# Block-diagonal phi factor moved from GpSimd to VectorE, and the sums over k of out0 moved behind the last sums of the softmax

## The chip, the cores and the metric

The kernel runs on one core of a Trainium2 chip. The metric is device time in microseconds (us) of one execution. A core has TensorE (PE; its weight loads are shown apart as PEld), VectorE (DVE), ScalarE (ACT), GpSimd (POOL) and the sync engine (SP), whose queue issues nearly all DMAs here. Each engine runs its own instructions in the order in which they were written; semaphores are the only order between engines.

## The reference, cut to what matters

512 examples with 40 embedding rows of 32 numbers go through two "CIN" layers and a small tower:

```python
for wq, wk, wv, cw in params:                    # two layers
    x0_wk, x0_wv, xi_wq = inputs * wk, inputs * wv, res * wq
    phi = einsum('bfk,bgk->bkfg', x0_wk, xi_wq)  # an outer product for every b, k
    alpha = softmax(phi, axis=2)                 # over f
    x = alpha * transpose(x0_wv, (0, 2, 1))[:, :, :, None]
    res = einsum('bkc,cj->bjk', x.reshape(Bb, Kk, -1), cw[0])   # 200 outputs
    outs.append(res)
z = concatenate(outs, axis=1).sum(axis=-1)       # sum over k
```

The tower (three small matrix products) follows on `z`. Layer 0 has g = f = 40, layer 1 has g = 200.

## The kernel before, in words

Four examples (a quad, 4 x 32 = 128 partitions of b and k) are one unit; there are 128 quads, and a software pipeline of **turns** runs them. In turn t the engines work on several quads at once: layer 0 of quads t+2 to t+5, phi and exp of layer 1 of quad t, normalising and summing of quad t-1, and one contraction step of an earlier chunk of 32 quads (from turn 34 on). Every engine has a function `turn` that writes out its order for one turn; hardware loops run two turns per pass. Turns 2 to 21, 34 to 53 and 66 to 85 also gather embeddings of the next chunk (two indirect DMAs on GpSimd a turn); they are called **gather turns** here, the others **plain turns**.

What one turn does, as far as the change touches it:

- GpSimd: `make_abc` (L394, L395; waits for the DMA of `er`), `make_phi0` (L446, layer 0's phi into `x0`; waits until PE has turned the `x0` of that buffer), `make_w` (L402: `a_m = a_s - a_max`; L408: `wphi = a_m * mask`, a block-diagonal factor of 1280 columns), `make_as` (L416), `make_vsel` (L424), `add_pair` (L431; waits for the second exp of the turn), the gathers (L380), `scale_x0` (L436, L439), which ends layer 0's softmax of quad t+3.
- PE: `z0_of` (L780, out0 of the turn before summed over k with four short matmuls), `turn_x0` (L790, 13 transposes of `x0`; waits for `scale_x0` of the turn before), `turn_step` (L803), the last sums of the softmax (`sums_of`, L819), `phi_of` round 0 (L838), `contract` (L851), `spread_rec` (L874), then phi rounds 1 to 4 with other products between them (`out0_of` L863, `sums_of`, `xsum_of` L886 and L891). A phi round writes all of `pF`; so each round waits for the exp of the round before.
- ScalarE: `keep_z0` (L639, the k-sums out of PSUM), `keep_x0T` (L647, L651) and `keep_step` (L658) out of PSUM, `exp_0` (L692, layer 0's exp), then `exp_1` (L664) after each phi round, with `copy_rec` (L676, twice) and `split_c` (L682) behind the third, `keep_out0` (L670), `keep_xsum` (L688).
- VectorE: `rec_1` (L527), `add_z1` (L533), `norm` 0 and 1 (L542), `sum_0`, `rec_0` (L513, L520), `ends0` (L564, L565), `max_a` (L556), `norm` 2 and 3, `make_c` (L550), `low`, `guard0`, `shift0` (L569, L576, L583).
- SP's queue, in a turn's order: step block, `r_rows` store, step weights, `rec_bc` loads, `ea` load, `c_rows` stores (wait for `make_c`), `er` load, `u` load (waits for those stores), `x_scratch` store.

PSUM: `pR` has two banks, for the spread or copied reciprocals; its free columns in bank 0 hold two small tiles of layer 0 (`m0`, `low0`).

Of the kernel before, what the change touches and what calls it, by code (L numbers as in the profile page):

```python
# [5 lines left out]
ALU = mybir.AluOpType  # L6
# [3 lines left out]
AX_X = mybir.AxisListType.X  # L10

P = 128
B, F, K, G = 512, 40, 32, 200
NB = P // K
QUADS = B // NB
KH, KL = 2, 16
# [18 lines left out]
def counts(n):  # L35

    return not isinstance(n, int) or n > 0


def live(t):  # L40

    return not isinstance(t, int) or 0 <= t < QUADS


def last_quad(t):
    return isinstance(t, int) and t == QUADS - 1
# [32 lines left out]
def cin_tower(nc, ids, tables, dense, wa, wq1, wd, cw0, cw1, w1, b1, w2, b2, w3, consts, x_scratch, out):  # L79
    with ExitStack() as ctx:  # L80
        def sb(name, shape, dt=F32):
            return ctx.enter_context(nc.sbuf_tensor(name, shape, dt))
# [7 lines left out]
        def dram(name, shape):  # L90
# [10 lines left out]
        ident = cst[:, 0:P]  # L101
        delta = cst[:, P:P + K]
        quad = cst[:, P + K:P + K + NB]
        mask = sb("mask", [P, KL])
        mask8 = sb("mask8", [P, F8])
        sgn = sb("sgn", [P, 1])
        sel = sb("sel", [P, KH, K])
# [12 lines left out]
        er = sb("er", [P, F])  # L120
        ea = sb("ea", [P, KH * F])
        abc = sb("abc", [P, 2, 3, F])
        a_s = sb("a_s", [P, KH * F])
        a_max = sb("a_max", [P, KH])
        a_m = sb("a_m", [P, KH * F])
        ends = sb("ends", [P, 2])
        wphi = sb("wphi", [P, 2, KH * F * KL])
        vsel = sb("vsel", [P, 2, NB * (KH * Q * K + 1)])
# [42 lines left out]
        pZ1 = pO[:, 256:256 + G]  # L171
        m0 = pR[:, 0, 2 * G:2 * G + F]
        low0 = pR[:, 0, 2 * G + F:2 * G + 2 * F]

        names = """loaded_idx cw0_turned cw1_turned loaded loaded_top fetched zeroed const_step
            ekf_kept e2_kept rows_stored e_turned e_kept er_loaded ea_loaded abc_made as_made amax_made am_made w_made
            vsel_made phi0_made guard_step phi0_shifted exp0_made sum0_made rec0_made x0_scaled x0_made
            x0_turned x0T_kept out0_made out0_kept z0_made z0_kept c_made c_stored u_loaded xphi_made
            phi_made exp_made pair_made sums_made rec_made rec_spread rec_stored rec_copied mult_made x_summed xsum_kept spilled
# [198 lines left out]
        def _(pool):  # L378
# [16 lines left out]
                pool.tensor_tensor(abc[:, u, 1:3, :], er[:].unsqueeze(1).to_broadcast([P, 2, F]),  # L395
                                   w_row[:, 2:4, :], ALU.mult).then_inc(s["abc_made"], 1)

            def make_w(t, u):
                pool.wait_ge(s["amax_made"], t + 1)
                if counts(t):  # L400
                    pool.wait_ge(s["w_made"], t)
                pool.tensor_tensor(a_m[:].rearrange("p (h f) -> p h f", h=KH), a_s[:].rearrange("p (h f) -> p h f", h=KH),  # L402
                                   a_max[:].unsqueeze(2).to_broadcast([P, KH, F]),
                                   ALU.subtract).then_inc(s["am_made"], 1)
                if counts(5 * (t - 1)):
                    pool.wait_ge(s["phi_made"], t * 5 - 5)
                pool.wait_ge(s["am_made"], t + 1)
                pool.tensor_tensor(wphi[:, u, :].rearrange("p (f k) -> p f k", k=KL),  # L408
                                   a_m[:].unsqueeze(2).to_broadcast([P, KH * F, KL]),
                                   mask[:].unsqueeze(1).to_broadcast([P, KH * F, KL]), ALU.mult).then_inc(s["w_made"], 1)  # L410

            def make_as(t):
                pool.wait_ge(s["ea_loaded"], t * 16 + 16)
                if counts(t):
                    pool.wait_ge(s["am_made"], t)
                pool.tensor_tensor(a_s[:], ea[:], ws[:].rearrange("p h f -> p (h f)"), ALU.mult).then_inc(s["as_made"], 1)  # L416

            def make_vsel(t, u):
                if counts(t - 1):
# [40 lines left out]
            def turn(t, u, fetched, chunk):  # L460
                if live(t + 4):
                    make_abc(t + 4, u)
                    make_phi0(t + 4, u)
                if live(t + 1):
                    make_w(t + 1, 1 - u)
                if live(t + 2):
                    make_as(t + 2)
                if live(t):
                    make_vsel(t, u)
                    add_pair(t, u)  # L470
                if fetched is not None:
                    fetch_some(t, u, *fetched)
                if live(t + 3):
                    scale_x0(t + 3, 1 - u)
# [9 lines left out]
        def _(dve):  # L484
# [2 lines left out]
            dve.wait_ge(s["loaded"], 16 * N_LOADS)  # L487
            k = s["const_step"]
            dve.memset(sel[:], 0.0).then_inc(k, 1)
            dve.tensor_tensor(mask[:], delta[:, 0:KL], delta[:, KL:K], ALU.add).then_inc(k, 1)  # L490
            dve.tensor_reduce(mask8[:], ident.rearrange("p (f k) -> p f k", k=KL), AX_X, ALU.add).then_inc(k, 1)
            dve.tensor_reduce(sgn[:], delta[:, 0:KL], AX_X, ALU.add).then_inc(k, 1)
            for h in range(KH):
# [1 line left out]
                                delta[:, h:K:KH].unsqueeze(1).to_broadcast([P, F8, KL])).then_inc(k, 1)  # L495
            dve.wait_ge(k, 4)
            for h in range(KH):
                dve.tensor_copy(sel[:, h, h:K:KH], mask[:]).then_inc(k, 1)
            dve.tensor_scalar(sgn[:], sgn[:], 2.0, -1.0, ALU.mult, ALU.add).then_inc(k, 1)
            half = P // 2  # L500
            for a in range(2):
# [47 lines left out]
                    dve.wait_ge(s["c_stored"], t * 32)  # L549
                dve.tensor_tensor(c1[:], pO[:, 0:G], wq1_row[:], ALU.mult).then_inc(s["c_made"], 1)  # L550

            def max_a(t):
                dve.wait_ge(s["as_made"], t + 1)
                if counts(t):
                    dve.wait_ge(s["am_made"], t)
                dve.tensor_reduce(a_max[:], a_s[:].rearrange("p (h f) -> p h f", h=KH), AX_X, ALU.max  # L556
                                  ).then_inc(s["amax_made"], 1)

            def ends0(t, u):
                dve.wait_ge(s["abc_made"], t + 1)  # L560
# [25 lines left out]
            def turn(t, u, fetched, chunk):  # L586
                step = chunk is not None and step_of(t)
                if live(t - 1):
                    rec_1(t - 1)
                if step:  # L590
                    add_z1(t, chunk)
                if live(t - 1):
                    norm(t - 1, 1 - u, 0)
                    norm(t - 1, 1 - u, 1)
                if live(t + 3):
                    sum_0(t + 3, 1 - u)
                    rec_0(t + 3)
                if live(t + 4):
                    ends0(t + 4, u)
                if live(t + 2):  # L600
                    max_a(t + 2)
                if live(t - 1):
                    norm(t - 1, 1 - u, 2)
                    norm(t - 1, 1 - u, 3)
                if live(t + 2):
                    make_c(t + 2)
                if live(t + 4):
                    low(t + 4, u)
                    guard0(t + 4, u)
                    shift0(t + 4, u)  # L610
# [13 lines left out]
        def _(act):  # L624
# [47 lines left out]
            def copy_rec(t, j):  # L672

                act.wait_ge(s["mult_made"], t * 4 + j + 1)
                act.wait_ge(rec_loaded[j], t * 16 + 16)
                nc.scalar.copy(pR[:, j, 0:KH * G], rec_bc[:, j, :]).then_inc(s["rec_copied"], 1)  # L676

# [22 lines left out]

            def turn(t, u, fetched, chunk):
                step = chunk is not None and step_of(t)
                if live(t + 1):
                    keep_z0(t + 1)
                if live(t + 2):
                    keep_x0T(t + 2, step)
                if step:
                    keep_step(t)
                if live(t + 3):
                    exp_0(t + 3, 1 - u)  # L710
                for r in range(Q):
                    if live(t):
                        exp_1(t, u, r)
                    if r == 2 and live(t - 1) and not last_quad(t - 1):
                        copy_rec(t - 1, 0)
                        copy_rec(t - 1, 1)
                    if r == 2 and live(t + 1):
                        split_c(t + 1, 1 - u)
                if live(t + 2):
                    keep_out0(t + 2)  # L720
                if fetched is not None:
                    major_some(u, *fetched)
                if live(t - 1):
                    keep_xsum(t - 1)
# [40 lines left out]
        def _(pe):  # L765
# [59 lines left out]
            def phi_of(t, u, r, step=False):  # L825
                if r == 0:
                    pe.wait_ge(s["xphi_made"], t + 1)
                    pe.wait_ge(s["w_made"], t + 1)
                    n = min(t + 3, QUADS) if isinstance(t, int) else t + 3
                    pe.wait_ge(s["x0T_kept"], n)  # L830
                    if step:
                        pe.wait_ge(s["step_kept"], t - LAG + 1)
                else:
                    pe.wait_ge(s["exp_made"], t * 5 + r)
                for h in range(KH):
                    for b in range(NB):
                        n = (h * Q + r) * P
                        ins = pe.matmul(pF[:, b, h * G:(h + 1) * G], wphi[K * b:K * b + K, u, n:n + P],  # L838
                                        xphi[K * b:K * b + K, u, h * G:(h + 1) * G], start=True, stop=True,
                                        skip_group_check=True)  # L840
                ins.then_inc(s["phi_made"], 1)
# [62 lines left out]

            def turn(t, u, fetched, chunk):
                step = chunk is not None and step_of(t)
                if live(t + 1):
                    z0_of(t + 1)
                if live(t + 2):
                    turn_x0(t + 2, u)  # L910
                if step:
                    turn_step(t)
                if live(t - 1):
                    sums_of(t - 1, 1 - u, Q - 1)
                if live(t):
                    phi_of(t, u, 0, step)
                if step:
# [165 lines left out]
```

## Time and profile before

| | us |
|---|---|
| median of 3 runs (2907.79 to 2914.09) | 2912.62 |
| the profiled execution | 2911.25 |
| its span, first to last instruction | 2909.4 |
| PE busy | 2620.9 (90%) |
| GpSimd busy | 2349.9 (81%) |
| VectorE busy | 1973.9 (68%) |
| ScalarE busy | 1700.7 (58%) |

A row of the timeline below gives the start, the time in us, the engine, the line, the operation, the tile written and read, shapes, the count of instructions merged into the row, and in brackets the idle time ahead of it with what ended it. Rows that overlap on one engine are normal: an instruction's record starts before the previous one's ends, so that distances from start to start say how long an engine is held. A `x16` row of PE is one round of 16 matmuls.

### The profile page before, as it was taken

What the parts mean: (1) busy time and instruction counts of PE and PEld (TensorE: products, weight loads), DVE (VectorE), ACT (ScalarE), POOL (GpSimd) and SP (SyncE); (2) the same over time, 40 slices, a digit from 0 to 9 for tenths busy, and PEclk for the clock granted to TensorE, in tenths of its full rate; (3) what the DMA queues carried; (4) which work ended last, traced back from release to release, by engine and by line L of the source; (5) the groups of instructions that cost most, each with busy time, mean ns of one, the idle gap of its engine ahead of it and who ended that gap; (6) DMA issues with size and microseconds to landing.
All of it is one profiled execution on the core that took longest, in us unless ns stands there. A gap on an engine that the chain in (4) does not pass through costs nothing.

```text
span 2909.4 us, 103325 instructions
## 1 busy us (share of the span) xinstructions
PE 2620.9 (90%) x42256; PEld 2067.8 (71%) x42256; DVE 1973.9 (68%) x1919; ACT 1700.7 (58%) x2243; POOL 2349.9 (81%) x1444
## 2 busy tenths in 40 slices
PE   0668989889999999999999999999999999999977
PEld 0546767667777777777777777777777777777745
DVE  1356767667777777767777677677778777777630
ACT  1346666656666666666666666665666666666521
POOL 6859999978888899988888899887888888888600
PEclk9989999999999999999999999999999999999979
DMA  3321111121222222222222222222222222222222
GB/s 89 88 61 53 51 54 52 53 64 52 56 63 69 62 75 61 71 78 68 71 71 66 68 68 64 65 67 78 75 65 70 76 63 71 71 65 73 70 81 91
DMA packets 207020, 197.02 MB, mean 68 GB/s; under 512 B 52281, under 2 KB 205497, under 8 KB 206938
## 3 DMA queue, kind: packets, MB, share of 16 engines
q1 hardware_dynamic: 201818, 193.26, 23.8%
q0 software_dynamic: 5120, 2.63, 0.6%
q8 instruction: 55, 0.90, 0.1%
q14 instruction: 27, 0.22, 0.0%
HBM read 141.48 MB, written 62.03 MB: 70 GB/s over the span
## 4 chain that ended last, share of the span: by engine, by line
PE 43%; POOL 19%; issue 11%; DVE 9%; DMA 8%; ACT 6%; SPq 4%; ACTq 0%; DVEq 0%; POOLq 0%
PE pO L863 10%; PE pF L838 9%; PE pSX L886 6%; PE pSX L819 6%; DVE ex L542 5%; PE pF L790 5%; POOL x L439 4%; POOL pair L431 4%; DMA er<-e_rows 3%; POOL x L436 3%; POOL x L446 3%; ACT ex L664 2%; POOL stage L380 2%; DVE sum L513 2%; PE pR L874 2%
## 5 line engine op out<-in xcount | busy, mean ns | idle before, releaser
L664 ACT ACTIVATE ex<-pF 128x1600 f32<-128x1600 f32 x640 | 967.3, 1511 | 659.0 <-PE pF L838 658.4
L542 DVE TENSOR_TENSOR ex<-ex,pR 128x2000 f32<-128x2000 f32 x512 | 1121.5, 2232 | 131.5 <-PE pR L874 86.5
L838 PE MATMUL pF<-xphi,wphi 32*128 32x200 f32 x10240 | 619.4, 356 | 78.2 <-ACT ex L664 56.0
L863 PE MATMUL pO<-cw_sb,x0T 124*128 124x200 f32 (+1 forms) x3328 | 634.9, 342 | 1.5 <-ACT x0T L651 1.5
L863 PEld LDWEIGHTS pO<-cw_sb,x0T 124*128 124x128 f32 (+1 forms) x3328 | 556.6, 191 | 62.5 <-issue 60.3
L838 PEld LDWEIGHTS pF<-xphi,wphi 32*128 32x128 f32 x10240 | 422.8, 185 | 236.2 <-ACT ex L664 104.1
L527 DVE RECIPROCAL rec<-pSX 128x200 f32<-128x200 f32 x128 | 180.2, 1408 | 564.6 <-PE pSX L819 564.6
L431 POOL TENSOR_TENSOR pair<-ex 128x1600 f32<-128x1600 f32 x128 | 460.4, 3597 | 23.7 <-ACT ex L664 23.7
L439 POOL TENSOR_TENSOR x<-x,abc 128x1600 f32<-128x1600 f32 x128 | 462.6, 3614 | 10.0
L886 PE MATMUL pSX<-ex,vsel 128*32 128x200 f32 x8192 | 443.6, 335 | 0.6 <-DVE ex L542 0.6
L446 POOL TENSOR_TENSOR x<-abc 128x1600 f32<-128x1600 f32 x128 | 368.4, 2878 | 51.4 <-PE pF L790 45.2
L436 POOL TENSOR_TENSOR x<-x,rec 128x1600 f32<-128x1600 f32 x128 | 369.8, 2889 | 5.7 <-DVE rec L520 4.4
L819 PE MATMUL pSX<-ex,sel 128*32 128x200 f32 x6144 | 345.6, 343 | 0.3 <-ACT xsum L688 0.3
L408 POOL TENSOR_TENSOR wphi<-a_m,mask 128x1280 f32<-128x1280 f32 x128 | 302.9, 2366 | 22.6 <-PE pF L838 4.6
L790 PE MATMUL pF<-cst,x 128*124 128x128 f32 (+1 forms) x1664 | 213.8, 281 | 88.8 <-POOL x L439 88.8
L886 PEld LDWEIGHTS pSX<-ex,vsel 128*32 128x32 f32 x8192 | 246.1, 111 | 64.0 <-DVE ex L542 0.8
L647 ACT COPY x0T<-pF 124x512 f32<-124x512 f32 x384 | 201.2, 593 | 120.1 <-PE pF L790 117.5
L790 PEld LDWEIGHTS pF<-cst,x 128*124 128x124 f32 (+1 forms) x1664 | 187.3, 144 | 94.1 <-issue 87.0
L394 POOL TENSOR_TENSOR abc<-er,w_row 128x40 f32<-128x40 f32 x128 | 34.4, 269 | 267.9 <-DMA er<-e_rows 259.0
L513 DVE TENSOR_REDUCE sum<-x 128x40 f32<-128x1600 f32 x128 | 232.1, 1813 | 23.7 <-ACT x L692 23.7
L819 PEld LDWEIGHTS pSX<-ex,sel 128*32 128x32 f32 x6144 | 162.0, 110 | 112.0 <-issue 69.5
L583 DVE TENSOR_TENSOR x<-x,pR 128x1600 f32<-128x1600 f32 x128 | 233.0, 1821 | 6.9 <-POOL x L446 2.1
(87 smaller groups left out, 2532.7 us busy)
## 6 DMA issues: line engine op xcount, KB each, us to landing
rec_bc<-r_rows SPq DMA_DIRECT2D x254, 200.0 KB
c_rows<-c SPq DMA_DIRECT2D x256, 100.0 KB
u<-c_rows SPq DMA_DIRECT2D x128, 200.0 KB, 2.4
cwq<-cw_b SPq DMA_DIRECT2D x96, 195.3 KB
x_scratch<-xsum SPq DMA_DIRECT2D x128, 125.0 KB, 2.7
xq<-x_scratch SPq DMA_DIRECT2D x96, 125.0 KB
r_rows<-rec SPq DMA_DIRECT2D x127, 50.0 KB, 1.9
ex<-cw_b SPq DMA_DIRECT2D x32, 195.3 KB
```

The lines of the kernel that those rows point to most:

```text
L408: pool.tensor_tensor(wphi[:, u, :].rearrange("p (f k) -> p f k", k=KL), a_m[:].unsqueeze(2).to_broadcast([P, KH * F, KL]), mask[:].unsquee ...
L431: pool.tensor_tensor(pair[:], ex[:, u, :, 0, :], ex[:, u, :, 1, :], ALU.add).then_inc(s["pair_made"], 1)
L436: pool.tensor_tensor(v, v, rec0[:].unsqueeze(2).to_broadcast([P, F, F]), ALU.mult).then_inc(s["x0_scaled"], 1)
L439: pool.tensor_tensor(v, v, abc[:, u, 2, :].unsqueeze(1).to_broadcast([P, F, F]), ALU.mult).then_inc(s["x0_made"], 1)
L446: pool.tensor_tensor(x0[:, u, :].rearrange("p (g f) -> p g f", f=F), abc[:, u, 1, :].unsqueeze(2).to_broadcast([P, F, F]), abc[:, u, 0, :] ...
L542: dve.tensor_tensor(ex[:, u, b, :, :], ex[:, u, b, :, :], pR[:, b % 2, 0:KH * G].unsqueeze(1).to_broadcast([P, Q, KH * G]), ALU.mult).then ...
L664: nc.scalar.activation(ex[:, u, :, r, :], pF[:, :, 0:KH * G], ACT.Exp).then_inc(s["exp_made"], 1)
L790: ins = pe.transpose(pF[0:n, ch // 4, (ch % 4) * P:(ch % 4 + 1) * P], x0[:, u, ch * ROWS0:ch * ROWS0 + n], ident)
L819: ins = pe.matmul(pS[K * b:K * b + K, :], sel[:, h, :], src, start=(r == 2 and h == 0), stop=(r == Q - 1 and h == KH - 1), skip_group_chec ...
L838: ins = pe.matmul(pF[:, b, h * G:(h + 1) * G], wphi[K * b:K * b + K, u, n:n + P], xphi[K * b:K * b + K, u, h * G:(h + 1) * G], start=True, ...
L863: ins = pe.matmul(pO[:, 0:G], x0T[0:n, ch, :], cw0_sb[0:n, ch, :], start=(ch == 0), stop=(ch == NCH - 1))
L886: pe.matmul(pX[K * c:K * c + K, 0:G], w[:, h * Q + c, :], ex[:, u, b, c, h * G:(h + 1) * G], start=False, stop=False, skip_group_check=True)
```

## The change

- `make_w` leaves GpSimd. VectorE makes `wphi` with two `scalar_tensor_tensor` instructions of 640 columns, (a_s - a_max) * mask, right behind `max_a`, which now belongs to the next quad instead of the one after it. `a_m` is gone. `a_s` gets two buffers.
- `mask` moves into free columns of `pR`'s second bank. `copy_rec(1)`, which writes that bank, waits for `w_made` of that turn and stands behind the fourth exp instead of the third.
- On PE `z0_of` moves from the head of the turn to behind the last sums, ahead of phi round 0. On ScalarE `keep_z0` moves from the head to behind `keep_x0T` and `keep_step`, ahead of `exp_0`.

```diff
-        mask = sb("mask", [P, KL])
-        a_s = sb("a_s", [P, KH * F])
+        a_s = sb("a_s", [P, 2, KH * F])
-        a_m = sb("a_m", [P, KH * F])
+        mask = pR[:, 1, 2 * G:2 * G + KL]
...
-            def make_w(t, u):
-                pool.wait_ge(s["amax_made"], t + 1)
...
-                pool.tensor_tensor(wphi[:, u, :].rearrange("p (f k) -> p f k", k=KL),
-                                   a_m[:].unsqueeze(2).to_broadcast([P, KH * F, KL]),
-                                   mask[:].unsqueeze(1).to_broadcast([P, KH * F, KL]), ALU.mult).then_inc(s["w_made"], 1)
...
-                if live(t + 1):
-                    make_w(t + 1, 1 - u)
                 if live(t + 2):
-                    make_as(t + 2)
+                    make_as(t + 2, u)
...
+            def make_w(t, u):
+                dve.wait_ge(s["amax_made"], t + 1)
+                if counts(5 * (t - 1)):
+                    dve.wait_ge(s["phi_made"], t * 5 - 5)
+                for h in range(KH):
+                    n = F * KL
+                    dve.scalar_tensor_tensor(
+                        out=wphi[:, u, h * n:(h + 1) * n].rearrange("p (f k) -> p f k", k=KL),
+                        in0=a_s[:, u, h * F:(h + 1) * F].unsqueeze(2).to_broadcast([P, F, KL]),
+                        scalar=a_max[:, h:h + 1], in1=mask.unsqueeze(1).to_broadcast([P, F, KL]),
+                        op0=ALU.subtract, op1=ALU.mult).then_inc(s["w_made"], 1)
...
-                if live(t + 2):
-                    max_a(t + 2)
+                if live(t + 1):
+                    max_a(t + 1, 1 - u)
+                    make_w(t + 1, 1 - u)
...
             def copy_rec(t, j):
                 act.wait_ge(s["mult_made"], t * 4 + j + 1)
+                if j == 1:
+                    act.wait_ge(s["w_made"], KH * min(t + 3, QUADS) if isinstance(t, int) else t * KH + 3 * KH)
...
-                if live(t + 1):
-                    keep_z0(t + 1)
                 if live(t + 2):
                     keep_x0T(t + 2, step)
                 if step:
                     keep_step(t)
+                if live(t + 1):
+                    keep_z0(t + 1)
...
-                    if r == 2 and live(t - 1) and not last_quad(t - 1):
-                        copy_rec(t - 1, 0)
-                        copy_rec(t - 1, 1)
+                    if r in (2, 3) and live(t - 1) and not last_quad(t - 1):
+                        copy_rec(t - 1, r - 2)
...
-                if live(t + 1):
-                    z0_of(t + 1)
                 if live(t + 2):
                     turn_x0(t + 2, u)
                 if step:
                     turn_step(t)
                 if live(t - 1):
                     sums_of(t - 1, 1 - u, Q - 1)
+                if live(t + 1):
+                    z0_of(t + 1)
```

## Rows read from the trace of the kernel before

**Rows 1.** Timeline of VectorE: `rec_1`, one per turn, ends of two stretches.

```profile
892.75 1.41 DVE L527 RECIPROCAL rec<-pSX 128x200 f32<-128x200 f32 x1 [4.33 <-PE pSX L819]
...
1251.49 1.41 DVE L527 RECIPROCAL rec<-pSX 128x200 f32<-128x200 f32 x1 [4.64 <-PE pSX L819]
...
2019.32 1.41 DVE L527 RECIPROCAL rec<-pSX 128x200 f32<-128x200 f32 x1 [3.59 <-PE pSX L819]
...
2699.61 1.41 DVE L527 RECIPROCAL rec<-pSX 128x200 f32<-128x200 f32 x1 [3.59 <-PE pSX L819]
```

**Rows 2.** Timeline of PE and ScalarE at the head of a plain turn.

```profile
2456.36 0.51 PE L780 MATMUL pO<-cst,out 128*100 128x4 f32 x4
...
2456.73 1.61 PE L790 MATMUL pF<-cst,x 128*124 128x128 f32 x13
...
2458.49 0.89 PE L819 MATMUL pSX<-ex,sel 128*32 128x200 f32 x16
...
2459.26 1.58 ACT L692 ACTIVATE x<-x 128x1600 f32<-128x1600 f32 x1
...
2459.55 0.96 PE L838 MATMUL pF<-xphi,wphi 32*128 32x200 f32 x16 [0.17 <-ACT xqT L658]
...
2462.29 0.96 PE L838 MATMUL pF<-xphi,wphi 32*128 32x200 f32 x16
```

**Rows 3.** Timeline of a gather turn: GpSimd's order, PE and ScalarE beside it.

```profile
1613.65 3.61 POOL L431 TENSOR_TENSOR pair<-ex 128x1600 f32<-128x1600 f32 x1
...
1626.35 1.63 PE L790 MATMUL pF<-cst,x 128*124 128x128 f32 x13 [1.17 <-POOL x L439]
...
1628.90 1.58 ACT L692 ACTIVATE x<-x 128x1600 f32<-128x1600 f32 x1
...
1630.90 0.32 POOL L402 TENSOR_TENSOR a_m<-a_s,a_max 128x80 f32<-128x80 f32 x1
...
1631.92 0.96 PE L838 MATMUL pF<-xphi,wphi 32*128 32x200 f32 x16
...
1632.95 1.51 ACT L664 ACTIVATE ex<-pF 128x1600 f32<-128x1600 f32 x1 [1.08 <-PE pF L838]
...
1633.69 0.36 POOL L416 TENSOR_TENSOR a_s<-ea,ws 128x80 f32<-128x80 f32 x1
...
1634.70 3.60 POOL L431 TENSOR_TENSOR pair<-ex 128x1600 f32<-128x1600 f32 x1
```

**Rows 4.** Timeline where `add_pair` waits for the second exp.

```profile
1281.86 1.51 ACT L664 ACTIVATE ex<-pF 128x1600 f32<-128x1600 f32 x1 [1.08 <-PE pF L838]
...
1283.44 3.59 POOL L431 TENSOR_TENSOR pair<-ex 128x1600 f32<-128x1600 f32 x1 [0.56 <-ACT ex L664]
```

**Rows 5.** Groups by line: VectorE forms (busy us, mean ns of one | idle before).

```profile
L583 DVE TENSOR_TENSOR x<-x,pR 128x1600 f32<-128x1600 f32 x128 | 233.0, 1821 | 6.9 <-POOL x L446 2.1 <-DVE pR L576 0.2
...
L576 DVE SCALAR_TENSOR_TENSOR pR<-abc,ends,pR 128x40 f32<-128x40 f32 x128 | 33.9, 265 | 4.6
```

**Rows 6.** Timeline of a plain turn: norms 2 and 3, the product they feed, `make_c`, the next `make_abc`.

```profile
2448.97 4.38 DVE L542 TENSOR_TENSOR ex<-ex,pR 128x2000 f32<-128x2000 f32 x2
...
2453.26 0.36 DVE L550 TENSOR_TENSOR c<-pO,wq_row 128x200 f32<-128x200 f32 x1
...
2455.39 0.86 PE L886 MATMUL pSX<-ex,vsel 128*32 128x200 f32 x16
...
2458.61 0.27 POOL L394 TENSOR_TENSOR abc<-er,w_row 128x40 f32<-128x40 f32 x1 [2.43 <-DMA er<-e_rows]
```

**Rows 7.** Timeline: two rounds of sums on PE, start to start.

```profile
2453.16 0.89 PE L819 MATMUL pSX<-ex,sel 128*32 128x200 f32 x16
...
2453.86 0.86 PE L819 MATMUL pSX<-pair,sel 128*32 128x200 f32 x16
```

**Rows 8.** Timeline where `keep_z0` waits for nothing but the k-sums.

```profile
600.73 0.51 PE L780 MATMUL pO<-cst,out 128*100 128x4 f32 x4 [2.68 <-ACT e_f L633]
...
601.38 0.17 ACT L639 COPY z0T<-pO 100x8 f32 x1 [0.89 <-PE pO L780]
```

More of the change, by code:

```diff
@@ L173, in cin_tower @@
         low0 = pR[:, 0, 2 * G + F:2 * G + 2 * F]
+        mask = pR[:, 1, 2 * G:2 * G + KL]
         names = """loaded_idx cw0_turned cw1_turned loaded loaded_top fetched zeroed const_step
-            ekf_kept e2_kept rows_stored e_turned e_kept er_loaded ea_loaded abc_made as_made amax_made am_made w_made
+            ekf_kept e2_kept rows_stored e_turned e_kept er_loaded ea_loaded abc_made as_made amax_made w_made
             vsel_made phi0_made guard_step phi0_shifted exp0_made sum0_made rec0_made x0_scaled x0_made
@@ L396, in make_abc, with make_as @@
                                    w_row[:, 2:4, :], ALU.mult).then_inc(s["abc_made"], 1)
-            def make_w(t, u):
-                pool.wait_ge(s["amax_made"], t + 1)
[L400 to L407, printed above, removed]
-                pool.tensor_tensor(wphi[:, u, :].rearrange("p (f k) -> p f k", k=KL),
-                                   a_m[:].unsqueeze(2).to_broadcast([P, KH * F, KL]),
-                                   mask[:].unsqueeze(1).to_broadcast([P, KH * F, KL]), ALU.mult).then_inc(s["w_made"], 1)
-            def make_as(t):
+            def make_as(t, u):
                 pool.wait_ge(s["ea_loaded"], t * 16 + 16)
-                if counts(t):
-                    pool.wait_ge(s["am_made"], t)
-                pool.tensor_tensor(a_s[:], ea[:], ws[:].rearrange("p h f -> p (h f)"), ALU.mult).then_inc(s["as_made"], 1)
+                if counts(t - 1):
+                    pool.wait_ge(s["w_made"], t * KH - KH)
+                pool.tensor_tensor(a_s[:, u, :], ea[:], ws[:].rearrange("p h f -> p (h f)"), ALU.mult).then_inc(s["as_made"], 1)
             def make_vsel(t, u):
@@ L489, in _ @@
             dve.memset(sel[:], 0.0).then_inc(k, 1)
-            dve.tensor_tensor(mask[:], delta[:, 0:KL], delta[:, KL:K], ALU.add).then_inc(k, 1)
+            dve.tensor_tensor(mask, delta[:, 0:KL], delta[:, KL:K], ALU.add).then_inc(k, 1)
             dve.tensor_reduce(mask8[:], ident.rearrange("p (f k) -> p f k", k=KL), AX_X, ALU.add).then_inc(k, 1)
@@ L497, in _ @@
             for h in range(KH):
-                dve.tensor_copy(sel[:, h, h:K:KH], mask[:]).then_inc(k, 1)
+                dve.tensor_copy(sel[:, h, h:K:KH], mask).then_inc(k, 1)
             dve.tensor_scalar(sgn[:], sgn[:], 2.0, -1.0, ALU.mult, ALU.add).then_inc(k, 1)
@@ L550, in make_c, with max_a @@
                 dve.tensor_tensor(c1[:], pO[:, 0:G], wq1_row[:], ALU.mult).then_inc(s["c_made"], 1)
-            def max_a(t):
+            def max_a(t, u):
                 dve.wait_ge(s["as_made"], t + 1)
                 if counts(t):
-                    dve.wait_ge(s["am_made"], t)
-                dve.tensor_reduce(a_max[:], a_s[:].rearrange("p (h f) -> p h f", h=KH), AX_X, ALU.max
+                    dve.wait_ge(s["w_made"], t * KH)
+                dve.tensor_reduce(a_max[:], a_s[:, u, :].rearrange("p (h f) -> p h f", h=KH), AX_X, ALU.max
                                   ).then_inc(s["amax_made"], 1)
+            def make_w(t, u):
[9 more added lines that the diff above has]
+                        op0=ALU.subtract, op1=ALU.mult).then_inc(s["w_made"], 1)
             def ends0(t, u):
@@ L827, in phi_of @@
                     pe.wait_ge(s["xphi_made"], t + 1)
-                    pe.wait_ge(s["w_made"], t + 1)
+                    pe.wait_ge(s["w_made"], t * KH + KH)
                     n = min(t + 3, QUADS) if isinstance(t, int) else t + 3
```

## The prediction

> **What bounds the kernel now.** I read the page's shares of busy time first. They name PE, with GpSimd next, but they are means over two kinds of turn. So I then took the distance between `rec_1` instructions, one per turn [rows 1]: in the second gather stretch 892.75 to 1251.49 is 17 turns, 21.10 us each; in the last plain stretch 2019.32 to 2699.61 is 34 turns, 20.01 us each. Of the 128 turns 60 are gather turns and some 65 more are full plain turns.
>
> The timeline shows why they differ. In a plain turn PE hardly pauses. Its head is a race with ScalarE [rows 2]: k-sums at 2456.36, `x0` transposes at 2456.73 (I call that moment X), last sums at X+1.76, phi round 0 at X+2.82 after only 0.17 of idle, phi round 1 at X+5.56. Round 1 needs the exp of round 0, which on ScalarE stands behind `exp_0` (2459.26, X+2.53); from the start of `exp_0` to round 1 it is 3.03 us. From round 1 to the end of the turn PE has no gap worth the name, so **a turn is as long as X to round 1, plus a fixed rest**. In a gather turn PE waits 1.17 for GpSimd's `x0` [rows 3]; there the loop is GpSimd's own: X, `make_phi0`, `make_w`, ..., `add_pair`, gathers, `scale_x0`, next X. From `add_pair` to the next X it is 12.70 us (1613.65 to 1626.35), and `add_pair` stands at X+8.35 (1634.70).
>
> **GpSimd loses make_w.** From `a_m` to `a_s` it is 2.79 us (1630.90 to 1633.69) [rows 3], removed in every turn. In a plain turn GpSimd waits 2.43 us for `er` [rows 6], so it buys nothing there. In a gather turn it could take 2.79 off the loop, but `add_pair` also waits for the second exp, and where that wait shows alone, it starts 1.58 after that exp starts [rows 4]; that exp starts 1.03 after phi round 1 (1631.92 to 1632.95) [rows 3]. So `add_pair` can't start before round 1 + 2.61. In the row's turn round 1 is at X+5.57, the release at X+8.18, and the actual start at X+8.35: of the 2.79 us only **0.17 us can be had**, up to 0.4 where the loop began late. What is late next is the exps, hence again X to round 1.
>
> **VectorE gains make_w.** The trace has no such instruction of 640 columns. The nearest form is the same operation with 40 columns and a PSUM operand, 265 ns; the slope is at most 1821 ns / 1600 columns = 1.14 ns [rows 5]. So one takes at most 0.265 + 600 x 1.14 ns = 0.95 us, two with the wait for `a_max` between 1.7 and 2.0; I take 1.8. The bound above: half rate, 0.265 + 600 x 2.28 ns = 1.63 each, some 3.3 for both. The bound below is 1.2, at double that rate. A gain is excluded, since `max_a` stays and the instructions are new. Queued behind them are norms 2 and 3, `make_c`, and layer 0's guard and shift. Norm 3 ended at 2453.35 and the product that reads it started at 2455.39 [rows 6], so **2.04 us are free**; by the lengthening worked out below that product comes 0.7 later, which makes it 2.7. So 1.8 costs nothing and anything up to 2.7 costs nothing. `make_c` being later moves SP's `c_rows` stores, the `er` and `u` loads and the `x_scratch` store behind them by as much, and the next turn's step block and `r_rows` store by at most that. `make_abc` came 5.35 behind `make_c` (2453.26 to 2458.61); with 1.8 more and a longer turn it comes near X+3.4 in a plain turn, and the exps release `add_pair` only near X+8.9, after about 5 us of GpSimd work without `make_w`. So the later `er` is covered.
>
> The Trainium skill speaks against this instruction in one place. Its page "Vector Engine (DVE) Microarchitecture Reference", section 5.2, says that a VectorE port streams at full rate only over runs of at least two adjacent words, and gives 1.73 ns per column where one source hops at every element. `a_s` is read with step 0 along 16 columns, which is no such run. By that figure, as an estimate, the two would take about 2.6 us, still under 2.7. No row here shows a step of 0 from SBUF, only one from PSUM (`shift0`, 1.14 ns with its fixed part).
>
> **mask in PSUM, and copy_rec.** The first `copy_rec` keeps its place. The second moves behind the fourth exp, into ScalarE's wait for round 4, and its new wait for `w_made` is over by then: `make_w` ends about when norm 2 began before plus 1.8 (2450.8 on the scale of rows 6), the fourth exp later. Queued behind that wait is only the fifth exp. I price it at zero, both ways by at most 0.2.
>
> **The k-sums behind the last sums.** This is the term that decides. On PE it is only an exchange: the transposes start 0.37 earlier after the turn before (2456.36 to 2456.73) [rows 2], and the k-sums fill the pause ahead of round 0. ScalarE pays. `keep_z0` used to stand ahead of the copies of `x0`, which wait for PE's transposes anyway; now it stands directly ahead of `exp_0` and waits for k-sums that PE starts only behind the sums. Step by step from X: sums at X+1.76 [rows 2]; one round of sums holds PE 0.70 (2453.16 to 2453.86) [rows 7], so k-sums at X+2.46; where `keep_z0` waits for them alone, it starts 0.65 after them (600.73 to 601.38) [rows 8], so X+3.11; it holds ScalarE for some 0.14 of its 0.17, so `exp_0` at X+3.25 instead of X+2.53. Round 1 follows 3.03 later at X+6.28 instead of X+5.56: **0.72 us later**. PE is through with round 0, `contract` and `spread_rec` by X+5.5 and stands idle for the rest.
>
> The sum. In a plain turn 0.72 is lost and 0.37 of k-sums ahead of X is gone: +0.35, 20.01 to 20.36. In a gather turn X hangs on GpSimd, so the 0.37 is no gain: `exp_0` was at X+2.55 (1628.90), now X+3.25; round 1 goes from X+5.57 to X+6.27, `add_pair` is released at X+8.88, and the next X follows 12.70 later: 21.58 instead of 21.10, +0.48. In all 65 x 0.35 + 60 x 0.48 = 22.8 + 28.8 = **51.6 us**. The turns without a step (before turn 34) have a shorter head of the same order and go by the same terms. On the profiled execution that is 2911.25 + 51.6 = 2962.9; its time is 1.4 below the median of the runs, so I say **2963**. If the wait for the k-sums and the short copy add 0.55 instead of 0.72, it is 65 x 0.18 + 60 x 0.31 = 30 us (2943); if 1.0, 65 x 0.63 + 60 x 0.76 = 87 us (3000).
>
> **Rivals.** (1) *Faster: the move frees the head.* If `keep_z0` finds its k-sums done when ScalarE gets to it, `exp_0` keeps its distance from X. Plain turns lose the 0.37 ahead of X, gather turns take the 0.17 to 0.4 (I take 0.22: X+5.57+2.61+12.70 = 20.88): -65 x 0.37 - 60 x 0.22 = -37, 2876 us. For it: PE no longer has the k-sums ahead of the transposes, and GpSimd's 2.79 is real. Against it: PE's sums alone keep the k-sums until X+2.46, and `exp_0` used to start at X+2.53. It decides only if the 0.65 us of [rows 8] were an effect of that one place. (2) *Slower still: VectorE becomes the bound.* If the two instructions run at half rate, 3.3 us in all, norm 3 is 0.6 past the 2.7 that are free, and PE's last product waits in each plain turn; gather turns have more room. 65 x 0.6 = 39 more: 3002 us. For it: the operand form that the page warns of; against it, every VectorE row with one PSUM operand runs near one column per ns. It decides from 2.7 us on. (3) *No change:* `keep_z0` costs about 0.4 and the relief of GpSimd pays in gather turns: 65 x 0.03 + 60 x (0.40 - 0.22 - 0.17) is near 0, 2913 us.
>
> **How the numbers follow.** Forecast (0.55 to 1.0 lost in the head) 0.70; rival 1 0.13; rival 2 0.10; rival 3 0.07. The range 2925 to 3003 holds the forecast's cases and rival 2 and leaves out rivals 1 and 3. Faster by over 0.2% (some 6 us, about what a measurement here tells from no change): 0.14; within it 0.07; slower 0.79.
>
> **What would show it.** In the trace after: `exp_0` near X+3.25 with idle time ahead of `keep_z0` that ends with the k-sums; round 1 near X+6.3; idle PE ahead of round 1 of about 0.8 in plain turns; `add_pair` in gather turns waiting for the exp; plain turns of 20.3 to 20.4 and gather turns of 21.5 to 21.6; the two new instructions at 0.8 to 0.95 us each with PE's last product not waiting for VectorE. It is wrong if `exp_0` stays at X+2.5, or if gather turns fall below 21.

## The result and the profile after

The changed kernel takes 2982.23 us in the median (2979.36 to 2988.12) against 2912.74 us before: a ratio of **1.0243, 95% interval 1.0229 to 1.0256**. It is slower, by 69.5 us. The forecast was 2963 us with a range of 2925 to 3003.

Timeline of the kernel after, `rec_1` of VectorE, first and last of a run of regular turns in each of the two stretches of [rows 1]:

```profile
1049.62 1.41 DVE L510 RECIPROCAL rec<-pSX 128x200 f32<-128x200 f32 x1 [3.20 <-PE pSX L817]
...
1222.72 1.41 DVE L510 RECIPROCAL rec<-pSX 128x200 f32<-128x200 f32 x1 [3.21 <-PE pSX L817]
...
2316.50 1.41 DVE L510 RECIPROCAL rec<-pSX 128x200 f32<-128x200 f32 x1 [1.89 <-PE pSX L817]
...
2581.65 1.41 DVE L510 RECIPROCAL rec<-pSX 128x200 f32<-128x200 f32 x1 [1.95 <-PE pSX L817]
```

The first pair is 8 gather turns, 21.64 us each (before 21.10); the second 13 plain turns, 20.40 us each (before 20.01). The forecast was 21.58 and 20.36.

Timeline of the kernel after at the head of a plain turn, PE and ScalarE, to be held beside [rows 2]. X is 2497.18, the start of the transposes:

```profile
2497.18 1.64 PE L788 MATMUL pF<-cst,x 128*124 128x128 f32 x13
...
2499.78 0.52 PE L778 MATMUL pO<-cst,out 128*100 128x4 f32 x4
...
2500.43 0.17 ACT L636 COPY z0T<-pO 100x8 f32 x1 [0.56 <-PE pO L778]
2500.53 1.54 ACT L691 ACTIVATE x<-x 128x1600 f32<-128x1600 f32 x1
...
2503.51 0.96 PE L836 MATMUL pF<-xphi,wphi 32*128 32x200 f32 x16 [0.58 <-ACT ex L661]
```

ScalarE stands idle 0.56 us ahead of the copy of the k-sums, and what ends it is PE's k-sums. The copy starts 0.65 after them, `exp_0` at X+3.35 (before X+2.53) and phi round 1 at X+6.33 (before X+5.56), with PE idle ahead of it.

Timeline of the kernel after in a gather turn, to be held beside [rows 3]; X is 1111.62:

```profile
1111.62 1.63 PE L788 MATMUL pF<-cst,x 128*124 128x128 f32 x13 [1.18 <-POOL x L424]
...
1114.94 1.54 ACT L691 ACTIVATE x<-x 128x1600 f32<-128x1600 f32 x1
...
1117.92 0.96 PE L836 MATMUL pF<-xphi,wphi 32*128 32x200 f32 x16 [0.55 <-ACT ex L661]
...
1120.53 3.60 POOL L416 TENSOR_TENSOR pair<-ex 128x1600 f32<-128x1600 f32 x1 [1.91 <-ACT ex L661]
```

`add_pair` now waits 1.91 us for the exp, at X+8.91 instead of X+8.35: GpSimd has been relieved into a wait. Over the whole kernel, from the waits of the kernel after (engine, line, what it waited for: total us, times, longest):

```profile
POOL abc L393 <- DMA er<-e_rows: 514.3, 122, 31.6
...
POOL pair L416 <- ACT ex L661: 200.0, 127, 7.8
...
ACT z0T L636 <- PE pO L778: 72.9, 126, 1.7
```

In the kernel before the same three waits were 259.0, 23.7 and 11.0 us. GpSimd's busy time fell from 2349.9 to 2022.0 us, VectorE's rose from 1973.9 to 2191.7.

Group of the two new instructions by line in the kernel after:

```profile
L549 DVE SCALAR_TENSOR_TENSOR wphi<-a_s,a_max,pR 128x640 f32<-128x640 f32 x256 | 214.1, 878 | 16.4 <-DVE a_max L539 0.2
```

878 ns each, and 1.67 us for a pair, whose records overlap; the forecast said at most 0.95 each and took 1.8 with the wait.

Where the 71.6 us between the two spans lie, by `rec_1` of the turn named (turns before 34 have no step; the last line is what follows the last `rec_1`):

| stretch | before | after | difference | forecast |
|---|---|---|---|---|
| start to turn 22 (20 gather turns, stepless) | 603.77 | 620.13 | +16.4 | 9.6 |
| 22 to 34 (plain, stepless) | 244.91 | 256.36 | +11.4 | 4.2 |
| 34 to 54 (gather) | 429.48 | 437.11 | +7.6 | 9.6 |
| 54 to 66 (plain) | 243.33 | 251.04 | +7.7 | 4.2 |
| 66 to 86 (gather) | 430.79 | 441.62 | +10.8 | 9.6 |
| 86 to the last `rec_1` (plain) | 844.41 | 856.12 | +11.7 | 14.4 |
| after it | 112.71 | 118.62 | +5.9 | 0 |

From turn 34 to the last `rec_1` the sum is met, 37.9 against 37.8, but so close only by luck: the single stretches miss by 1.2 to 3.5 us either way. They hold single turns of 23 to 28 us at their ends, which differ by some us from trace to trace; the stretch from 54 to 66 took 243.3 to 249.3 us in the five kernels of this document with the k-sums at the head, whose regular plain turns are all 20.0 long. The regular turns are the better measure: +0.54 in gather turns (forecast 0.48) and +0.39 in plain ones (0.35).

Ahead of turn 34 twice as much was lost as forecast. There PE's granted clock differs. Busy time by stretch of the kernel after, two neighbouring plain stepless turns (length; busy of PE, weight loads, VectorE, ScalarE, GpSimd; granted clock, DMA share, GB/s):

```profile
705.50:725.60 20.10, 18.72 (x325) 14.86 (x324) 16.71 (x16) 12.70 (x16) 14.59 (x8) 1.00 0.19 52
725.60:748.90 23.30, 21.94 (x327) 17.78 (x326) 16.90 (x16) 12.70 (x16) 14.56 (x8) 0.85 0.17 46
```

The same work takes 3.2 us more at a mean clock of 0.85. The timeline shows where the clock is lost, in the second of the two turns (723.05 is its X); the first line is of the turn two before:

```profile
688.80 0.96 PE L836 MATMUL pF<-xphi,wphi 32*128 32x200 f32 x16 [1.07 <-ACT ex L661]
...
727.13 0.95 PE L872 MATMUL pR<-rec,spread 32*128 32x200 f32 x8 [0.29 <-DVE rec L510]
...
729.15 1.72 PE L836 MATMUL pF<-xphi,wphi 32*128 32x200 f32 x16 [1.07 <-ACT ex L661]
```

Phi round 1, after 0.29 and 1.07 us of idle, takes 1.72 us for its 16 matmuls, where a round takes 0.96: part of it went at the lower of the two levels (1.2 GHz). The pauses do not decide it by themselves: two turns before, the same 0.29 and 1.07 us were followed by a round of 0.96. Of the stepless turns of this kernel some kept 1.00 and some fell to 0.92 or 0.85. In regular turns with a step the pause ahead of round 1 is 0.55 to 0.58 us, in gather turns with another of 1.18 at the head, and the granted clock stays at 1.00.

The stepless turns that kept 1.00 are 21.3 to 21.5 us long in gather turns and 20.1 to 20.3 in plain ones, 0.37 and 0.45 more than before (21.04 and 19.73 on average). For 20 and 12 turns that makes about 13 us, an estimate from these rows, beside 13.8 forecast and 27.8 measured; the rest, some 15 us, goes with the clock.

### The profile page after: what moved, and what is told of

It is laid out like the page before. It is cut to its first block, busy times and chain, and to the rows that moved or that the text cites. A ratio compares the mean times of both kernels' runs of the same rounds, so it can differ in the third digit from the quotient of the medians.

```text
span 2981.0 us, 103242 instructions
## 1 busy us (share of the span) xinstructions
PE 2659.6 (89%) x42256; PEld 2110.1 (71%) x42256; DVE 2191.7 (74%) x2175; ACT 1706.7 (57%) x2243; POOL 2022.0 (68%) x1188
## 4 chain that ended last, share of the span: by engine, by line
PE 51%; POOL 14%; issue 12%; DVE 7%; DMA 5%; ACT 5%; SPq 4%; DVEq 0%; ACTq 0%; POOLq 0%
PE pO L861 13%; PE pF L836 11%; PE pSX L817 8%; PE pSX L884 6%; PE pF L788 5%; DVE ex L525 4%; ACT ex L661 4%; POOL x L424 4%; POOL pair L416 3%; POOL x L421 3%; DMA er<-e_rows 3%; POOL stage L379 2%; PE pSX L889 2%; DVE sum L496 1%; PE pO L778 1%
## 5 line engine op out<-in xcount | busy, mean ns | idle before, releaser
L836 PE MATMUL pF<-xphi,wphi 32*128 32x200 f32 x10240 | 628.5, 360 | 127.1 <-ACT ex L661 126.9
L861 PE MATMUL pO<-cw_sb,x0T 124*128 124x200 f32 (+1 forms) x3328 | 666.2, 354 | 1.4 <-ACT z0T L636 0.8
L861 PEld LDWEIGHTS pO<-cw_sb,x0T 124*128 124x128 f32 (+1 forms) x3328 | 587.1, 199 | 65.2 <-issue 63.3
L421 POOL TENSOR_TENSOR x<-x,rec 128x1600 f32<-128x1600 f32 x128 | 369.9, 2890 | 4.8 <-DVE rec L503 3.6
L549 DVE SCALAR_TENSOR_TENSOR wphi<-a_s,a_max,pR 128x640 f32<-128x640 f32 x256 | 214.1, 878 | 16.4 <-DVE a_max L539 0.2
```

The source lines that it names most:

```text
L421: pool.tensor_tensor(v, v, rec0[:].unsqueeze(2).to_broadcast([P, F, F]), ALU.mult).then_inc(s["x0_scaled"], 1)
L861: ins = pe.matmul(pO[:, 0:G], x0T[0:n, ch, :], cw0_sb[0:n, ch, :], start=(ch == 0), stop=(ch == NCH - 1))
```

## The experiments

Theory A: the k-sums' copy waits ahead of `exp_0` and delays phi round 1; nothing else in the change costs. Theory B: `make_w` on VectorE costs, by later norms and a later `make_c`. Theory C: in stepless turns the longer pause lets PE's clock fall, on top of A. The kernels with the k-sums back at the head or with a part of the change alone say which part costs; the later ones take single waits apart.

### One part undone: the k-sums back at the head

```diff
--- after
+++ e1_ksums_back
 PE
+                if live(t + 1):
+                    z0_of(t + 1)
                 if live(t + 2):
                     turn_x0(t + 2, u)
...
-                if live(t + 1):
-                    z0_of(t + 1)
 ScalarE
+                if live(t + 1):
+                    keep_z0(t + 1)
                 if live(t + 2):
                     keep_x0T(t + 2, step)
                 if step:
                     keep_step(t)
-                if live(t + 1):
-                    keep_z0(t + 1)
```

> The changed kernel with one part undone: the k-sums on PE and their copy on ScalarE stand at the head of the turn again; make_w stays on VectorE, mask in PSUM, a_s doubled. Theory A (the loss comes from the short copy that waits ahead of exp_0): exp_0 back at X+2.5, plain turns 20.0 us, gather turns 20.6 to 20.9 since GpSimd is relieved and add_pair waits for the exp, no turns of 23 us; 2880 to 2900 us. Theory B (the loss comes from make_w on VectorE, the later norms and make_c): nothing of it is undone, 2975 to 2990 us.

Measured: 2899.73 us, ratio to the kernel before 0.9951 (0.9934 to 0.9967). Plain turns 20.0, gather turns with a step 20.89. So everything else in the change, `make_w` on VectorE with the mask in PSUM and the second `copy_rec` one exp later, costs nothing and gives 0.5%. Timeline of this kernel in a gather turn:

```profile
1041.69 1.63 PE L788 MATMUL pF<-cst,x 128*124 128x128 f32 x13 [0.73 <-POOL x L424]
...
1044.23 1.58 ACT L691 ACTIVATE x<-x 128x1600 f32<-128x1600 f32 x1
...
1047.26 0.96 PE L836 MATMUL pF<-xphi,wphi 32*128 32x200 f32 x16
...
1049.87 3.60 POOL L416 TENSOR_TENSOR pair<-ex 128x1600 f32<-128x1600 f32 x1 [0.50 <-ACT ex L661]
```

`exp_0` is back at X+2.54, round 1 at X+5.57, and `add_pair` at X+8.18 waits for the exp: of the 2.79 us taken from GpSimd only 0.2 us per gather turn with a step arrive, and 0.4 in those without (20.62 against 21.04).

### One part alone: the kernel before with the k-sums moved

The edit is the reverse of the one above, made in the kernel before.

> The kernel before with one part of the change alone: the k-sums and their copy moved behind the last sums; make_w stays on GpSimd. Theory A: exp_0 at X+3.3, plain turns 20.4 us, gather turns about 21.6 because add_pair is now released by the exp and not by GpSimd's own queue, some stepless turns of 23 us; 2965 to 2990 us, the whole loss without VectorE. Theory B: 2905 to 2920 us.

Measured: 2985.53 us, ratio 1.0243 (1.0225 to 1.026). It is the whole loss of the change, without any work on VectorE. Gather turns took 21.64, plain ones 20.39. Timeline of this kernel:

```profile
2098.01 0.17 ACT L639 COPY z0T<-pO 100x8 f32 x1 [0.56 <-PE pO L780]
2098.11 1.54 ACT L692 ACTIVATE x<-x 128x1600 f32<-128x1600 f32 x1
...
2101.09 0.96 PE L838 MATMUL pF<-xphi,wphi 32*128 32x200 f32 x16 [0.58 <-ACT ex L664]
```

The same idle time, 0.56 on ScalarE and 0.58 on PE, as in the kernel after. Some stepless turns lose the clock here too (0.92 or 0.85). Theory B falls.

### Whose order costs, PE's or ScalarE's

```diff
--- after
+++ e3_copy_behind_exp0
-                if live(t + 1):
-                    keep_z0(t + 1)
                 if live(t + 3):
                     exp_0(t + 3, 1 - u)
+                if live(t + 1):
+                    keep_z0(t + 1)
```

> The changed kernel with one line moved: on ScalarE the copy of the k-sums stands behind exp_0 instead of ahead of it; PE keeps the k-sums behind the last sums. Theory A1 (the loss is ScalarE's, since exp_0 waits behind the copy): exp_0 back at X+2.55; the copy near X+4.0 now holds contract, which waits for it, so phi round 1 comes at X+5.7 to X+6.1; plain turns 20.1 to 20.3 us, stepless ones 19.5, no clock under 1.0; 2915 to 2940 us. Rival A2 (the place of the k-sums on PE itself costs, whatever ScalarE does): 2970 to 2985 us.

Measured: 2915.96 us, ratio 1.0017 (1.0005 to 1.003). One line on ScalarE takes back 66 of the 70 us: A1 holds. Plain turns are 20.16 long; what is late in them is the product that waits for the copy, as expected. Timeline of this kernel:

```profile
2343.44 1.58 ACT L691 ACTIVATE x<-x 128x1600 f32<-128x1600 f32 x1
...
2344.88 0.20 ACT L636 COPY z0T<-pO 100x8 f32 x1
...
2345.22 0.92 PE L849 MATMUL pO<-cwq,xqT 125*128 125x200 f32 x4 [0.33 <-ACT z0T L636]
```

One thing was not as expected: the stepless plain turns are 19.5 long in the main, but a few are 21.2, and the granted clock over 640 to 820 us is 0.97, not 1.00. One of them, from the timeline of this kernel:

```profile
742.86 0.95 PE L872 MATMUL pR<-rec,spread 32*128 32x200 f32 x8 [0.29 <-DVE rec L510]
744.20 1.64 PE L836 MATMUL pF<-xphi,wphi 32*128 32x200 f32 x16 [0.39 <-ACT ex L661]
```

So the clock falls here behind pauses of 0.29 and 0.39 us, shorter than the 0.55 and 0.28 of the same turns with the k-sums at the head (`e1_ksums_back`), where regular turns keep 1.00. That speaks against the length of the pause as the whole reason.

### Filling the pause

`FILL` is 6 in `e4_fill_idle` and 3 in `e4b_fill_three`; what these matmuls make is not used.

```diff
--- after
+++ e4_fill_idle
                 if live(t - 1):
                     spread_rec(t - 1, 0)
+                if not step and live(t) and live(t - 1):
+                    for i in range(FILL):
+                        pe.matmul(pSX[:, 450:512], ident, cst[:, 0:62], start=True, stop=True, skip_group_check=True)
```

> The changed kernel with six matmuls more (62 columns, into unused columns of a bank) in each turn without a step, placed in PE's idle time ahead of phi round 1; they add work and shorten nothing by themselves. Theory C (in stepless turns PE's idle time of about 1.3 us lets the granted clock fall to half, which makes turns of 22 to 23 us): no granted clock under 1.0 there, stepless gather turns near 21.4 and plain ones near 20.2, some 25 us less in all: 2950 to 2960 us. Rival D (these long turns come from DMAs or GpSimd): the same 2982 us or more.

> The same filling of PE's idle time in stepless turns as in e4_fill_idle with three matmuls instead of six. Six held the clock at 1.0 but added some 0.45 us to each stepless turn. Theory C: with three the clock still holds and the addition shrinks, stepless gather turns 21.4 to 21.6, plain ones 20.2 to 20.4: 2955 to 2965 us. If three leave too long a pause: some turns at half clock again, 2970 to 2982 us.

Measured: with six matmuls 2971.12 us (ratio 1.0199, 1.018 to 1.0217), outside what I expected (2950 to 2960): six are longer than the pause and add 0.3 to 0.4 us to each stepless turn over those of the kernel after that kept the clock; with three 2962.97 us (ratio 1.0184, 1.0166 to 1.0202), as expected. The same two kinds of stretch, busy time of the kernel with three:

```profile
692.90:713.00 20.10, 19.53 (x331) 15.59 (x330) 16.72 (x16) 12.71 (x16) 14.59 (x8) 1.00 0.21 52
713.00:733.30 20.30, 19.75 (x333) 15.81 (x332) 16.76 (x17) 12.70 (x16) 14.60 (x8) 1.00 0.20 53
```

The clock holds and no turn is longer than 20.3 there; stepless gather turns are 21.43. PE does more, and the kernel is 17 us faster by the ratios (19 by the medians, which are of different chips). So the loss beyond theory A comes with the clock, and filling the pause holds it; rival D falls. That the length of the pause is the reason is not shown: `e3_copy_behind_exp0` fell behind a shorter one. What the traces do show is that regular stepless turns lost the clock in all four kernels with the k-sums behind the last sums and the pause not filled, and in none with the k-sums at the head; why is open. With the clock held the loss over the kernel before of the same chip (2910.38) is 52.6 us; the forecast's sum, which did not know of the clock, was 51.6. So close a match is partly chance, since the 52.6 hold some 3 us behind the last `rec_1` that no term was meant for (116.0 us against 112.7 in the trace before).

### How much room VectorE has

The edit issues the two instructions of `make_w` twice, the second pair behind the first.

```diff
--- after
+++ e6_make_w_twice
                 for h in range(KH):
                     n = F * KL
                     dve.scalar_tensor_tensor(
...
+                        op0=ALU.subtract, op1=ALU.mult).then_inc(s["w_pre"], 1)
+                dve.wait_ge(s["w_pre"], t * KH + KH)
+                for h in range(KH):
...
                         op0=ALU.subtract, op1=ALU.mult).then_inc(s["w_made"], 1)
```

> The changed kernel with VectorE making wphi twice in each turn (3.4 to 3.5 us instead of 1.7), to see how much room VectorE has. My reading of the rows: norm 3 ends 0.66 us ahead of the product that reads it, so some 1.1 us of the added 1.75 shows in each plain turn (21.4 to 21.5), less in gather turns, where PE waits 1.2 us at the head anyway: 3035 to 3065 us. If VectorE already set the pace (theory B): 1.75 in every turn, about 3200 us. If its room is larger than read: 2982 us.

Measured: 3043.79 us, ratio 1.0444 (1.0427 to 1.0462). Plain turns went from 20.39 to 21.50, gather turns stayed at 21.64. From the waits and the timeline of this kernel:

```profile
PE pSX L892 <- DVE ex L525: 84.8, 103, 0.9
```

```profile
2302.39 4.38 DVE L525 TENSOR_TENSOR ex<-ex,pR 128x2000 f32<-128x2000 f32 x2
...
2306.83 0.89 PE L892 MATMUL pSX<-ex,vsel 128*32 128x200 f32 x16 [0.89 <-DVE ex L525]
```

Now PE's last product waits 0.89 us for norm 3. The second 1.7 us of work is charged at 1.1 in a plain turn, which leaves 0.6 of room behind the first pair; the first was covered.

### What the relief of GpSimd is worth

In `e1_ksums_back` GpSimd waits for the exp with two gathers still to do. The next two kernels open that order and then the one behind it.

```diff
--- e1_ksums_back
+++ e7_gathers_first
 GpSimd
                     make_vsel(t, u)
-                    add_pair(t, u)
                 if fetched is not None:
                     fetch_some(t, u, *fetched)
+                if live(t):
+                    add_pair(t, u)
```

```diff
--- e7_gathers_first
+++ e8_gathers_er_first
 SP
-                if live(t + 2):
-                    store_c(t + 2)
                 if live(t + 5):
                     load_er(t + 5)
+                if live(t + 2):
+                    store_c(t + 2)
```

> e1_ksums_back with GpSimd's two gathers ahead of add_pair, so that they fill its wait for the exp. The loop from the exp over add_pair to the next transposes loses 2.24 us and stops binding in gather turns. What is late next by the rows: make_c, then the er load behind it on SP's queue, then two turns of GpSimd work, 41.3 us for two turns: gather turns 20.65 instead of 20.9 (with a step), 20.6 as before without; 2885 to 2895 us. If that er loop doesn't bind: gather turns 20.0, 2845 to 2855 us.

Measured: 2885.73 us, ratio 0.9915 (0.9896 to 0.9933). In gather turns `add_pair` no longer waits, but `make_abc` does; timeline of two gather turns of this kernel:

```profile
1059.06 0.27 POOL L393 TENSOR_TENSOR abc<-er,w_row 128x40 f32<-128x40 f32 x1 [2.83 <-DMA er<-e_rows]
...
1066.09 3.60 POOL L416 TENSOR_TENSOR pair<-ex 128x1600 f32<-128x1600 f32 x1
...
1076.37 1.63 PE L789 MATMUL pF<-cst,x 128*124 128x128 f32 x13
...
1080.38 0.27 POOL L393 TENSOR_TENSOR abc<-er,w_row 128x40 f32<-128x40 f32 x1 [4.14 <-DMA er<-e_rows]
...
1097.67 1.63 PE L789 MATMUL pF<-cst,x 128*124 128x128 f32 x13 [1.15 <-POOL x L424]
```

The gather turns with a step alternate between 20.1 and 21.1, 20.6 on average, which fits a loop over two turns, through `make_c`, the `er` load behind it and GpSimd; the next kernel tests it. Those without a step are 20.4, shorter than the 20.6 expected.

> e7_gathers_first with the er load ahead of the c_rows stores on SP's queue, so that it no longer waits for make_c. By the rows nothing of GpSimd is late any more and PE sets all turns: gather turns 20.0 with a step and 19.7 to 19.9 without; 2840 to 2855 us. If the er load wasn't what held e7, no gain over it.

Measured: **2843.49 us, ratio 0.9771 (0.9753 to 0.9788)**, faster than both kernels. Gather turns are as long as plain ones, PE sets them all. Timeline of VectorE of this kernel in gather turns:

```profile
1060.03 1.41 DVE L511 RECIPROCAL rec<-pSX 128x200 f32<-128x200 f32 x1 [1.78 <-PE pSX L818]
1079.94 1.41 DVE L511 RECIPROCAL rec<-pSX 128x200 f32<-128x200 f32 x1 [1.78 <-PE pSX L818]
1100.02 1.41 DVE L511 RECIPROCAL rec<-pSX 128x200 f32<-128x200 f32 x1 [1.78 <-PE pSX L818]
```

The last kernel is the kernel before with these two orders and nothing of the change.

> The kernel before (make_w on GpSimd, k-sums at the head) with the two orders of e8_gathers_er_first alone: gathers ahead of add_pair, er load ahead of the c_rows stores. It shows what the relief of GpSimd is worth once nothing else holds the gather turns. By the rows GpSimd's own queue sets them still: from X to the release of phi0 1.72, then phi0, make_w, a_s, vsel and the gathers, add_pair and scale_x0 back to back, 21.05 us as before, plain turns 20.0: 2905 to 2915 us. If the orders alone gave e8's gain: 2845 to 2855 us.

Measured: 2909.98 us, ratio 0.9992 (0.9982 to 1.0002). Gather turns stay at 21.07. So neither the orders alone (0) nor `make_w` on VectorE alone (0.5%) is worth much, and together they give 2.3%. Opened one after the other, GpSimd's own queue held the gather turns with a step at 21.1 us, the wait for the exp at 20.9, the `er` load at 20.6, and PE holds them at 20.0.

## Why the prediction was right, point by point

**GpSimd loses make_w: right.** The forecast gave the relief 0.17 to 0.4 us per gather turn because `add_pair` would wait for the exp. With the k-sums back at the head it was 0.2 in gather turns with a step (20.89 against 21.10) and 0.4 in those without. In the changed kernel itself nothing of it arrives, as forecast, since the exp is later.

**VectorE gains make_w: right.** 878 ns each lies under the 0.95 taken as the most. Timeline of a plain turn, first a line of the kernel before to go with [rows 6], then the kernel after:

```profile
2448.83 0.23 DVE L556 TENSOR_REDUCE a_max<-a_s 128x2 f32<-128x80 f32 x1
```

```profile
2489.22 0.23 DVE L539 TENSOR_REDUCE a_max<-a_s 128x2 f32<-128x80 f32 x1
2489.58 1.67 DVE L549 SCALAR_TENSOR_TENSOR wphi<-a_s,a_max,pR 128x640 f32<-128x640 f32 x2
2491.17 4.38 DVE L525 TENSOR_TENSOR ex<-ex,pR 128x2000 f32<-128x2000 f32 x2
...
2496.21 0.86 PE L884 MATMUL pSX<-ex,vsel 128*32 128x200 f32 x16
```

From `max_a` to norm 2 it was 0.14 us and is 1.95, so that the pair and its wait for `a_max` cost 1.81, the 1.8 forecast. Norm 3 ends at 2495.55, 0.66 ahead of the product, so the room was 2.5 us and not 2.7; the forecast did not count that norms 0 and 1 come later too, as they wait for PE's `spread_rec` behind the later k-sums (norm 0 at 2502.98, X+5.80, instead of 2462.31, X+5.58).

The prediction took a step of 0 for a source that hops at every element, for which the Trainium skill gives 1.73 ns per column ("Vector Engine (DVE) Microarchitecture Reference", section 5.2, measured there with hops of 4 KiB). That figure does not show here: from 265 ns at 40 columns [rows 5] to 878 ns at 640 it is 1.02 ns per column, with step 0 from SBUF.

**mask and copy_rec: no cost seen.** They were only run together with `make_w`; the three together lose nothing (0.9951 with the k-sums at the head).

**The k-sums: right in mechanism, place and size.** Forecast `exp_0` at X+3.25 and round 1 at X+6.28; measured X+3.35 and X+6.33. The 0.1 lies at the k-sums themselves, which start at X+2.60 rather than X+2.46: the round of sums ahead of them is followed by them after 0.82 us, not after the 0.70 of [rows 7]. The 0.65 from them to the copy is exact. The idle time of PE ahead of round 1 is 0.58, not 0.8, since round 0, `contract` and `spread_rec` follow the later k-sums.

**The sum: mis-sized in one term.** "The turns without a step have a shorter head of the same order and go by the same terms" holds only where the clock stays at 1.00 (+0.37 and +0.45 there). What it lacks is the clock: in some of these turns it fell, which cost some 15 of the 27.8 us measured for them against 13.8 forecast; three matmuls in the pause gave 17 to 19 us back. Their head lacks `contract`, so that PE's pause ahead of round 1 is 1.07 us instead of 0.58, but whether that is why the clock falls there is open. So the total of 69.5 us lies within the range, with a clock in it that the forecast did not think of. Another 5.9 us lie behind the last `rec_1`, which the sum did not hold. That tail was 115.9 to 118.8 us in the kernels with the k-sums at either place (118.8 with them at the head, 115.9 with them moved alone), so it is not tied to this cause, and why it was 112.7 in the profiled execution before is open.

**The rivals.** Rival 1 (faster) fell, as `exp_0` did move. Its half that was real, the relief of GpSimd, is the 0.5% of the first experiment. Rival 2 (VectorE) fell at 1.81 us; its mechanism showed when the work was doubled. Rival 3 needed 0.4 us for the copy; it cost 0.8. Its sum also took GpSimd's relief off twice, 0.22 and 0.17: by the prediction's own rows 0.4 us more would have made a gather turn 0.18 longer, and the total some 13 us slower, not unchanged.

## What to carry to other kernels

A short instruction that waits is as dear as what stands behind it on its engine: the k-sums' copy takes 0.17 us, and letting it wait for a later product directly ahead of an exp, on the way to the next matmul round, cost 2.4%, the fallen clock included. Before work is taken from the engine that seems to bound a turn, read for each of its waits how late the next releaser is; here the next two would bind within half a microsecond of the first, and the relief paid only after all were opened. Where a change shifts TensorE's pauses, price each kind of turn by itself and look at its granted clock: here only the turns without a step lost it.

## What the runs showed of the hardware

In the kernel after, the granted clock fell in some stepless turns in which PE paused 0.29 and 1.07 us close together, to a mean of 0.85 in the worst. After such a fall a round of 16 matmuls took 1.72 us instead of 0.96, and the turn 3.2 us more. Another turn with the same two pauses kept 1.00, turns of `e3_copy_behind_exp0` fell with pauses of 0.29 and 0.39, and gather turns with a step kept 1.00 with pauses of 1.18 and 0.55. So the length of a pause does not tell by itself where the clock falls; what does is open. Three matmuls without use in the pause kept it at 1.00 in all regular stepless turns.

A VectorE instruction with one operand broadcast from SBUF with step 0, one in PSUM and a pointer scalar ran at 1.02 ns per column. In plain turns it runs beside the first instruction of GpSimd's `scale_x0` (2489.26 to 2492.16 beside 2489.58 to 2491.25 in the turn shown above), which took as long as before, 2890 ns on average against 2889.
